# Token scatters without a pace, and the experts' padding as indirect transfers from GpSimd, in a graph-attention and mixture-of-experts kernel

## The chip, the cores and the metric

The kernel runs on one core of a Trainium2 chip. The metric is the device time of one execution in microseconds. The program is one launch that holds both layers.

## The reference, cut to what matters

```python
# x: (16, 512, 256) f32, adj: (16, 512, 512) i32
# 1. per batch: h = layernorm(x); 8 heads of 32; scores masked by adj; softmax; c = attn @ v
#    gate = sigmoid(concat(c, h) @ Wg.T + bg);  x = x + gate * h + (1 - gate) * c
# 2. over all 8192 tokens: h = layernorm(x)
w, idx = jax.lax.top_k(jax.nn.softmax(flat @ router_w), 2)      # 8 experts, 2 for each token
w = w / jnp.sum(w, axis=-1, keepdims=True)
cw = jnp.zeros((n, E)).at[jnp.arange(n)[:, None], idx].add(w)
y = einsum(silu(einsum(flat, Wg)) * einsum(flat, Wu), Wd)       # for each expert, 256 -> 512 -> 256
out = einsum('ne,enh->nh', cw, y) + silu(flat @ Sg) * (flat @ Su) @ Sd
x = x + out
```

## The kernel before, in words

All five engines run instruction streams written out by hand, which meet only through semaphores. The first layer goes through the 16 batches of 512 tokens in loop steps `b` from -1 to 17. A step has 32 positions `p` (8 heads by 4 tiles of 128 queries), and in each position an engine does its share of the score pipeline for batch `b` and some side work: the projections of batch `b + 1` (`pre`), the gate, the sum `x1` and the second layer norm of batch `b - 1` (`post`), and the routing of batch `b - 2` (`late`). `UNIT_AT`, `DVE_AT`, `POOL_AT` and `SCATTER_AT` say at which position each piece of side work stands. A position lasts some 1.7 us.

Routing of a batch: VectorE (DVE) picks the two best experts of each token and, with a running count for each expert, works out a row in `xg_dram` for each of the token's two copies (`place`, position 14, which ends with `idx`, L820). GpSimd (POOL) then sends the normalised tokens `xn2`, with weights, expert and token number in four extra columns, to these rows: eight indirect transfers `scatter(A, j)` (L923) of 128 rows of 260 floats. `xg_dram` has a region of 8192 + 512 rows for each of the 8 experts and 512 more rows (`UNUSED`). After the scatters POOL computes `rstd2` (position 24, L960) and writes the next batch's `xn2` (position 25, L966), which must wait until the scatters have read the old one. In steps 2 to 15 each scatter is held back until the score matmul of its own position has run.

The second layer runs in blocks of 512 tokens, four quarters `q` to a block: 16 blocks of the shared expert (n = 0 to 15), then 39 routed ones (seven of them of 256 tokens). The first blocks are interleaved with the last steps of attention (`seam`). While the shared blocks run, DVE turns the counts of tokens into tables: how many blocks each expert needs, and where each routed block starts (`count_blocks` in block 7, `split_blocks` and `locate_blocks` in block 8, `tables` in block 9, `half_tables` in block 10). Each small operation adds to the semaphores `s_k` or `s_tb`; `TB_N` of the latter says that the tables are there.

An expert's last block usually reaches past its last token. So the 512 rows behind each expert's tokens are filled with `pad`: zeros, and token numbers that point to 512 spare rows behind the output. In the kernel before, SP does this in blocks 10 to 13, two experts in each: it reads the row from `ends` into a register and issues one transfer of 520 KB (L1292). SP's queue also issues all other loads and stores of the layer, in the order of `body(n)`: the weights and tokens of the next block, then the padding, then, after a wait for the previous block's `yb`, its store and the load of `x1b`. Ahead of the first routed load (in `body(15)`) SP waits for all scatters (`s_scat`) and all padding (`s_tail`):

```python
                            sp.wait_ge(s_scat, nb * 2 * NT * 16)
                            sp.wait_ge(s_tail, experts * 16)
                            sp.wait_ge(s_pad, 32)
```

POOL in this layer sets up a few index ramps, sends the scatters of the last batch, and from block 17 on adds each routed block's result `yb` to `out` by accumulating indirect transfers (L1188).

Of the kernel before, what the change touches and what calls it, by code (L numbers as in the profile page):

```python
# [6 lines left out]
P = 128  # L7
# [3 lines left out]
I32 = mybir.dt.int32  # L11
U32 = mybir.dt.uint32
ALU = mybir.AluOpType
# [15 lines left out]
DVE_AT = {"choose": 3, "mark": 4, "weigh": 6, "place": 14, "stat": 8, "var": 12, "bias0": 4, "bias1": 16, "gate": 19,  # L29
          "x1": 20, "stat2": 21, "var2": 23}  # L30
POOL_AT = {"diff": 8, "x1": 10, "rstd": 12, "xn": 13, "rstd2": 24, "xn2": 25}
SCATTER_AT = {16 + j: j for j in range(8)}

SEAM_BANKS = {"L0": 5, "M0": 5, "C0": 4, "C1": 5, "R0": 4, "Z0": 5, "Z1": 4, "Z2": 5, "Z3": 4, "X0": 5, "X1": 4}
LAST_BANKS = {"L0": 5, "M0": 4, "R0": 5}
# [30 lines left out]
def attention_phase(nc, sems, held, banks, x, adj, wqkv, wgate, bg, router_w, xn_dram, x1_dram, xt2_dram, xg_dram,  # L66
# [26 lines left out]
    if True:  # L93
# [806 lines left out]
        def pool(pool):  # L900
# [26 lines left out]
            def at(b, p):  # L927
                par, att, pre, post = flags(b)
                B, A = b + 1, b - 1
                if p in SCATTER_AT and 2 <= b <= NB:  # L930
                    if att:
                        pool.wait_ge(s_full, b * POS + p)
                        pool.nop().then_inc(s_held_pool, 1)
                    scatter(b - 2, SCATTER_AT[p])
                if pre and p == POOL_AT["rstd"]:
                    pool.wait_ge(s_stat, B * (2 * NT + 1) + 2 * NT + 1)
                    pool.wait_ge(s_xn, B * NT)
                    pool.tensor_tensor(rstd[:, :], vr[:, :], mhalf[:, :], ALU.pow).then_inc(s_rstd, 1)
                if pre and p == POOL_AT["xn"] and not first(b):
                    pool.wait_ge(s_rstd, B + 1)  # L940
                    pool.nop().then_inc(s_held_pool, 1)
                    for i in range(NT):
                        pool.tensor_scalar(xn[:, i, :], xn[:, i, :], mv[:, i, 0:1], rstd[:, i:i + 1],
                                           ALU.subtract, ALU.mult).then_inc(s_xn, 1)
                if post and p in (POOL_AT["diff"], POOL_AT["x1"]):

                    pool.wait_ge(s_norm, A * 2 + 2)
                    pool.wait_ge(s_xp, A * 32 + 32)
                    if p == POOL_AT["diff"]:
                        pool.wait_ge(s_mix, A * 2)  # L950
                        pool.tensor_tensor(diff[:, :, :], xnp[:, :, :], c_tok[:, :, :],
                                           ALU.subtract).then_inc(s_d, 1)
                    else:
                        pool.wait_ge(s_st, A * 32)
                        pool.wait_ge(s_xn2, A * NT)
                        pool.tensor_tensor(x1[:, :, :], xp[:, :, :], c_tok[:, :, :],
                                           ALU.add).then_inc(s_d, 1)
                if post and p == POOL_AT["rstd2"]:
                    pool.wait_ge(s_stat2, A * (2 * NT + 1) + 2 * NT + 1)
                    pool.tensor_tensor(rstd2[:, :], vr2[:, :], mhalf[:, :], ALU.pow).then_inc(s_rstd2, 1)  # L960
                if post and p == POOL_AT["xn2"]:
                    pool.wait_ge(s_rstd2, A + 1)
                    pool.wait_ge(s_scat, A * 16 * 2 * NT)
                    pool.nop().then_inc(s_held_pool, 1)
                    for i in range(NT):
                        pool.tensor_scalar(xn2[:, i, 0:D], x1[:, i, :], mv2[:, i, 0:1], rstd2[:, i:i + 1],  # L966
                                           ALU.subtract, ALU.mult).then_inc(s_xn2, 1)
# [6 lines left out]
def ffn_phase(nc, sems, held, banks, att, w_dram, xt2_dram, x1_dram, xg_dram, out, ident, msum, s_scat, nb, slots,  # L974
# [49 lines left out]
    if True:  # L1024
        def sb(name, shape, dt=F32):
            return held.enter_context(nc.sbuf_tensor(name, shape, dt))
# [65 lines left out]
        hef = sb("hef", [P, NHALF])  # L1092
        htab_e = sb("htab_e", [P, NHALF], I32)
        htab_r = sb("htab_r", [P, NHALF], I32)
        tstart = sb("tstart", [P, experts])
        ends = sb("ends", [P, experts], I32)
        own = sb("own", [P, 1])
        wa = sb("wa", [P, NT])
        wb = sb("wb", [P, NT])
# [38 lines left out]

        TB_N = 20
        TH_N = 15  # L1140
        K0 = 9
        K1 = K0 + 8
        TK = 5
        SW = 1

# [15 lines left out]
        def pool(pool, scatter):  # L1161
# [2 lines left out]
            pool.iota(ki[:, :], [[BLOCK, MAXB]], base=0, channel_multiplier=0).then_inc(s_k, 1)  # L1164
            pool.iota(ei[:, :], [[1, experts]], base=0, channel_multiplier=0).then_inc(s_k, 1)
            pool.iota(ji[:, :], [[1, NL]], base=0, channel_multiplier=0).then_inc(s_k, 1)
            pool.iota(padi[:, :], [[P, NT]], base=TOKENS, channel_multiplier=1).then_inc(s_k, 1)
            pool.iota(si[:, :], [[-1, NHALF]], base=NHALF, channel_multiplier=0).then_inc(s_k, 1)
            pool.iota(oi[:, :, :], [[0, NPAIR], [HB, 2]], base=0, channel_multiplier=0).then_inc(s_k, 1)

            for j in range(2 * NT):
                scatter(nb - 1, j)

            def add(n, s, first):

# [21 lines left out]
        def sync(sp):  # L1197
# [48 lines left out]
            def body(n):  # L1246
# [16 lines left out]
                if after is not None:  # L1263
# [5 lines left out]
                    if after:  # L1269
                        load_shared(n + 1, 1 - s)  # L1270
                    else:
                        if isinstance(n, int) and n == SH - 1:

                            sp.wait_ge(s_scat, nb * 2 * NT * 16)
                            sp.wait_ge(s_tail, experts * 16)
                            sp.wait_ge(s_pad, 32)
                        if not before:
                            sp.wait_ge(s_tk, (n - SH) * TK)
                            sp.nop().then_inc(s_held_sp, 1)
                        load_routed(n + 1, 1 - s)  # L1280
                if n == HALF_TABLES:
# [3 lines left out]
                                 pad[:, :, 0:D]).then_inc(s_pad, 16)  # L1285
                    sp.dma_start(xg_dram[UNUSED:UNUSED + BLOCK].rearrange("(q p) d -> p q d", p=P),
                                 pad[:, :, :]).then_inc(s_pad, 16)
                if HALF_TABLES <= n < HALF_TABLES + experts // 2:

                    for e in range(2 * (n - HALF_TABLES), 2 * (n - HALF_TABLES) + 2):  # L1290
                        row = sp.value_load(ends[0:1, e:e + 1], min_val=0, max_val=(experts - 1) * region + TOKENS)
                        sp.dma_start(xg_dram[bass.ds(row, BLOCK)].rearrange("(p q) d -> p q d", q=NT),  # L1292
                                     pad[:, :, :]).then_inc(s_tail, 16)
                if before:

                    for j in range(2):
# [147 lines left out]
        def vector(dve):  # L1444
# [84 lines left out]
            def count_blocks():  # L1529
# [8 lines left out]
                dve.tensor_copy(of[:, :, :], oi[:, :, :]).then_inc(s_k, 1)  # L1538
                dve.tensor_copy(ef[:, :], ei[:, :]).then_inc(s_k, 1)
                dve.tensor_copy(jf[:, :], ji[:, :]).then_inc(s_k, 1)  # L1540
                dve.tensor_copy(pad[:, :, WT], padi[:, :]).then_inc(s_k, 1)
                dve.memset(ones_e[:, :], 1.0).then_inc(s_k, 1)
                dve.wait_ge(s_k, K1)
# [42 lines left out]
            def tables():  # L1586
# [5 lines left out]
                dve.tensor_tensor(ge1[:, :, :], ge0[:, :, :], over(ef[:, :], [P, NL, experts], "p (o e) -> p o e"),  # L1592
                                  ALU.mult).then_inc(s_k, 1)
                dve.wait_ge(s_k, K1 + 6)
                dve.tensor_reduce(tef[:, :], ge1[:, :, :], AX_X, ALU.add).then_inc(s_k, 1)
                chain(dve.tensor_reduce(jr[:, :], rows[:, :, :], AX_X, ALU.add))
                dve.wait_ge(s_k, K1 + 7)
                chain(dve.tensor_tensor(trf[:, :], trf[:, :], jr[:, :], ALU.add))
                chain(dve.tensor_copy(tab_r[:, :], trf[:, :]))
                dve.tensor_copy(ends[:, :], tstart[:, :]).then_inc(s_k, 1)  # L1600
                dve.wait_ge(s_k, K1 + 8)
                chain(dve.tensor_copy(tab_e[:, :], tef[:, :]))
                assert step[0] == TB_N, step

# [197 lines left out]
```

## Time and profile before

| | |
|---|---|
| runs | 1840.01, 1840.35, 1845.24 us |
| median | 1840.35 us |
| profiled execution | 1845.24 us |
| its span, first to last instruction | 1843.5 us |
| mean granted TensorE clock | 0.985 of full speed |
| busy: PE, weight loads, DVE, ACT, POOL | 1739.2, 1459.3, 1272.6, 1101.4, 654.2 us |
| attention alone | to about 885 us |
| shared blocks alone | about 1020 to 1165 us |

The profile is of the slowest of the three runs. Its busy times overlap one another. A stretch in which PE is busy throughout is set by PE; work of another engine there costs something only when PE comes to wait for it.

### The profile page before, as it was taken

To read this page: it belongs to the slowest core of one execution; us is meant where nothing else is said; L and a number is where in the kernel's file an instruction comes from. 1 tells how busy PE (TensorE), PEld (TensorE's weight loads), DVE (VectorE), ACT (ScalarE), POOL (GpSimd) and SP (SyncE) were. 2 spreads that over 40 slices of the span, in tenths; PEclk is the share of its full clock that TensorE was granted. 3 is DMA by queue.
4 is the path that set the end of the run, shared out by engine and by line. 5 is a ranking of instruction groups with operands and counts; after the bars stand their busy time and mean duration, and the time that the engine had idled before them with its cause. 6 is when DMAs were issued, how large, how long until landed. Compare 5 with 4: busy or idle time off the path is not lost. (4 is left out here: it accounts for less than half of the span.)

```text
span 1843.5 us, 36156 instructions
## 1 busy us (share of the span) xinstructions
PE 1739.2 (94%) x12613; PEld 1459.3 (79%) x12613; DVE 1272.6 (69%) x3153; ACT 1101.4 (60%) x2509; POOL 654.2 (35%) x479
## 2 busy tenths in 40 slices
PE   5999999899999999999799999999999999999996
PEld 4677777677777777777587888788888988898986
DVE  5667777777776777777554564577778777877773
ACT  4888888888888888888533333233444443434442
POOL 0135444345544444553230100014433343344334
PEclk8999999999999999999899999999999999999998
DMA  5444565555455555555232354346546556555553
GB/s 148 132 141 130 159 171 169 151 155 149 146 166 161 164 164 156 148 147 166 81 104 92 115 172 149 127 161 166 167 139 171 137 163 167 161 165 162 135 151 38
DMA packets 140947, 269.21 MB, mean 146 GB/s; under 512 B 15072, under 2 KB 92256, under 8 KB 135776
## 3 DMA queue, kind: packets, MB, share of 16 engines
q1 hardware_dynamic: 113760, 230.45, 40.6%
q0 software_dynamic: 26592, 35.67, 9.5%
q8 instruction: 103, 1.69, 0.4%
q10 hardware_dynamic: 416, 0.79, 0.2%
q14 instruction: 76, 0.62, 0.1%
HBM read 141.99 MB, written 74.52 MB: 117 GB/s over the span
## 5 line engine op out<-in xcount | busy, mean ns | idle before, releaser
L836 DVE CUSTOM_DVE_ANT_0 pf<-bank,bias_q 128x512 f32<-128x512 f32 x512 | 348.0, 687 | 207.2 <-PE bank L480 194.3
L1188 POOL DMA_INDIRECT out_x<-yb,ix x142 | 245.1, 1726 | 570.8 <-ACT yb L1412 465.9
L609 ACT ACTIVATE pf<-pf,nmax 128x512 f32<-128x512 f32 x512 | 373.4, 729 | 50.5 <-DVE nmax L836 45.4
L1424 ACT ACTIVATE ah<-am 128x512 fp32r<-128x512 f32 (+1 forms) x220 | 133.1, 605 | 441.2 <-DVE am L1492 439.7
L1323 PE MATMUL bank<-xh,wh 128*128 128x512 f32 (+1 forms) x880 | 337.0, 383 | 0.9 <-ACT pt L597 0.9
L490 PE MATMUL bank<-ident,pf 128*128 128x128 f32 x2048 | 312.6, 275 | 26.0 <-ACT pt L597 25.3
L1324 PE MATMUL bank<-xl,wh 128*128 128x512 f32 (+1 forms) x880 | 336.3, 382 | 0.0
L1325 PE MATMUL bank<-xh,wl 128*128 128x512 f32 (+1 forms) x880 | 336.2, 382 | 0.0
L490 PEld LDWEIGHTS bank<-ident,pf 128*128 128x128 f32 x2048 | 252.5, 141 | 82.6 <-issue 35.8
L597 ACT ACTIVATE pt<-bank 128x512 f32<-128x512 f32 x512 | 307.2, 600 | 12.9 <-PE bank L490 12.8
L480 PE MATMUL bank<-stack 96*128 96x512 f32 x512 | 237.1, 463 | 31.4 <-DMA stack<-qk 16.6
L1495 DVE TENSOR_TENSOR al<-am,ah 128x512 fp32r<-128x512 f32 (+1 forms) x220 | 146.7, 667 | 147.7 <-ACT ah L1424 144.2
L1323 PE MATMUL bank<-wh,ah 128*128 128x256 f32 x824 | 236.3, 287 | 1.5 <-issue 1.5
L1324 PE MATMUL bank<-wl,ah 128*128 128x256 f32 x824 | 232.8, 282 | 0.0
L1325 PE MATMUL bank<-wh,al 128*128 128x256 f32 x824 | 232.8, 282 | 0.0
L1492 DVE TENSOR_TENSOR am<-sg,bank 128x512 f32<-128x512 f32 (+1 forms) x220 | 142.9, 649 | 114.9 <-PE bank L1325 110.1
L923 POOL DMA_INDIRECT xg_dram<-xn,idx x128 | 142.9, 1116 | 152.5 <-DVE idx L820 78.7
L1325 PEld LDWEIGHTS bank<-xh,wl 128*128 128x128 f32 x880 | 166.5, 189 | 34.1
L1323 PEld LDWEIGHTS bank<-xh,wh 128*128 128x128 f32 x880 | 166.7, 189 | 33.6 <-issue 1.7
L1324 PEld LDWEIGHTS bank<-xl,wh 128*128 128x128 f32 x880 | 166.9, 190 | 31.7
L1422 ACT ACTIVATE sg<-bank 128x512 f32<-128x512 f32 (+1 forms) x220 | 124.8, 567 | 96.4 <-PE bank L1325 93.7
L480 PEld LDWEIGHTS bank<-stack 96*128 96x128 f32 x512 | 97.8, 191 | 83.9 <-issue 29.2
(209 smaller groups left out, 3147.6 us busy)
## 6 DMA issues: line engine op xcount, KB each, us to landing
raw<-in_w_all SPq DMA_DIRECT2D x39, 1536.0 KB, 6.8
stack<-qk SPq DMA_DIRECT2D x378, 128.0 KB, 2.4
xb<-xg_dram SPq DMA_DIRECT2D x32, 520.0 KB
adj_i<-in_adj SPq DMA_DIRECT2D x32, 512.0 KB, 5.1
xn<-in_x SPq DMA_DIRECT2D x16, 512.0 KB, 6.4
xn_dram<-xn SPq DMA_DIRECT2D x16, 512.0 KB
xp<-in_x SPq DMA_DIRECT2D x16, 512.0 KB, 6.7
xnp<-xn_dram SPq DMA_DIRECT2D x16, 512.0 KB, 7.9
```

The source lines that it names most:

```text
L480: pe.matmul(S[p % 2][:, :], stack[0:SR, hd, 0, P * tq:P * tq + P], stack[0:SR, hd, 1, :], start=True, stop=True).then_inc(s_full, 1)
L490: last = pe.transpose(T[ep % 2][:, P * kt:P * kt + P], pf[ep % RING][:, P * kt:P * kt + P], ident[:, :])
L597: act.activation(pt[r][:, j, :, P * (tq % 2):P * (tq % 2) + P], T[ep % 2][:, :].rearrange("p (k q) -> p k q", q=P), ACT.Copy).then_inc(t_f ...
L609: act.activation(pf[i][:, :], pf[i][:, :], ACT.Exp, bias=nmax[:, i:i + 1], scale=-1.0, accum_out=den[:, g, tq, j:j + 1]).then_inc(p_exp, 1)
L836: dve.tensor_tensor_reduce(pf[r][:, :], S[p % 2][:, :], bias_q[1 - par][:, tq, :], -SCALE, -3.0 * MASKED, ALU.add, ALU.min, nmax[:, r:r + ...
L923: pool.indirect_dma_start(out=xg_dram, out_offset=bass.IndirectOffsetOnAxis(ap=idx[:, i, k:k + 1], axis=0), in_=xn2[:, i, :], in_offset=No ...
L1188: pool.indirect_dma_start(out=out, out_offset=bass.IndirectOffsetOnAxis(ap=ix[n % RING][:, i:i + 1], axis=0), in_=yb[s][:, i, :], in_offse ...
L1323: pe.matmul(out_, lh, rh, start=first, stop=False)
L1324: pe.matmul(out_, lh, rl, start=False, stop=False)
L1325: return pe.matmul(out_, ll, rh, start=False, stop=last)
L1492: dve.tensor_tensor(am[m % 2][:, 0:cols], sg[m % 2][:, 0:cols], UB[m % 2][:, 0:cols], ALU.mult).then_inc(s_am, 1)
L1495: dve.tensor_tensor(al[s][:, m, 0:cols], am[m % 2][:, 0:cols], f32(ah[s][:, m, 0:cols]), ALU.subtract).then_inc(s_al, 1)
```

## The change

It has two parts. The eight scatters of a batch stand at positions 17 to 22 (two, two, one, one, one, one) and no longer wait for a score matmul. And the rows behind each expert's tokens are written by POOL: DVE makes a table `tidx` of their row numbers (8 experts by 4 tiles, for 128 partitions), and POOL, behind the last batch's scatters and a wait for the tables, sends 32 indirect transfers of 128 rows. The eight transfers of SP and the register loads ahead of them are gone; its wait counts 32 transfers. `pad` and what is written for each row stay, but for which of the 512 rows gets which spare token number.

```diff
-SCATTER_AT = {16 + j: j for j in range(8)}
+SCATTER_AT = {17: [0, 1], 18: [2, 3], 19: [4], 20: [5], 21: [6], 22: [7]}
...
-                if p in SCATTER_AT and 2 <= b <= NB:
-                    if att:
-                        pool.wait_ge(s_full, b * POS + p)
-                        pool.nop().then_inc(s_held_pool, 1)
-                    scatter(b - 2, SCATTER_AT[p])
+                if p in SCATTER_AT and (2 <= b <= NB if isinstance(b, int) else True):
+                    for j in SCATTER_AT[p]:
+                        scatter(b - 2, j)
...
+        toff = sb("toff", [P, experts, NT], I32)
+        tofff = sb("tofff", [P, experts, NT])
         tstart = sb("tstart", [P, experts])
-        ends = sb("ends", [P, experts], I32)
+        tidx = sb("tidx", [P, experts, NT], U32)
...
+            pool.iota(toff[:, :, :], [[0, experts], [P, NT]], base=0, channel_multiplier=1).then_inc(s_k, 1)
...
             for j in range(2 * NT):
                 scatter(nb - 1, j)
+
+            pool.wait_ge(s_tb, TB_N)
+            for e in range(experts):
+                for q in range(NT):
+                    pool.indirect_dma_start(
+                        out=xg_dram, out_offset=bass.IndirectOffsetOnAxis(ap=tidx[:, e, q:q + 1], axis=0),
+                        in_=pad[:, q, :], in_offset=None).then_inc(s_tail, 16)
...
-                            sp.wait_ge(s_tail, experts * 16)
+                            sp.wait_ge(s_tail, experts * NT * 16)
...
-                if HALF_TABLES <= n < HALF_TABLES + experts // 2:
-
-                    for e in range(2 * (n - HALF_TABLES), 2 * (n - HALF_TABLES) + 2):
-                        row = sp.value_load(ends[0:1, e:e + 1], min_val=0, max_val=(experts - 1) * region + TOKENS)
-                        sp.dma_start(xg_dram[bass.ds(row, BLOCK)].rearrange("(p q) d -> p q d", q=NT),
-                                     pad[:, :, :]).then_inc(s_tail, 16)
...
+                dve.tensor_copy(tofff[:, :, :], toff[:, :, :]).then_inc(s_k, 1)
...
+                dve.tensor_tensor(tofff[:, :, :], tofff[:, :, :],
+                                  over(tstart[:, :], [P, experts, NT], "p (e o) -> p e o"), ALU.add).then_inc(s_k, 1)
...
-                dve.tensor_copy(ends[:, :], tstart[:, :]).then_inc(s_k, 1)
-                dve.wait_ge(s_k, K1 + 8)
+                dve.tensor_copy(tidx[:, :, :], tofff[:, :, :]).then_inc(s_k, 1)
+                dve.wait_ge(s_k, K1 + 9)
```

`K0`, `K1` and the waits on `s_k` are raised by the operations added.

## Rows read from the trace of the kernel before

**Rows 1.** The page, part 1, whole kernel: busy us (share) xinstructions.

```profile
...
PE 1739.2 (94%) x12613; PEld 1459.3 (79%) x12613; DVE 1272.6 (69%) x3153; ACT 1101.4 (60%) x2509; POOL 654.2 (35%) x479
...
```

**Rows 2.** Stretches; columns are in the first row.

```profile
...
core 0: us, PE busy (x) PEld busy (x) DVE busy (x) ACT busy (x) POOL busy (x), PEclk, DMA share, GB/s
590.00:604.00 14.00, 13.73 (x120) 11.49 (x119) 10.21 (x24) 12.10 (x30) 9.03 (x9) 1.00 0.40 143
1076.00:1118.00 42.00, 42.00 (x237) 36.64 (x237) 23.13 (x50) 14.02 (x24) 0.00 (x0) 1.00 0.57 187
1084.00:1140.00 56.00, 56.00 (x318) 49.02 (x317) 28.67 (x56) 20.37 (x34) 0.00 (x0) 1.00 0.55 192
...
```

**Rows 3.** Waits of PE, 54 to 900 us: us in total, times, longest.

```profile
...
PE bank L480 <- DMA stack<-qk: 6.9, 15, 1.2
...
PE bank L400 <- POOL xn L966: 0.3, 1, 0.3
```

**Rows 4.** POOL in order of time, one batch: start, duration, [idle before <-releaser].

```profile
...
590.18 1.09 POOL L923 DMA_INDIRECT xg_dram<-xn,idx  x1 [0.18 <-issue]
...
596.92 1.92 POOL L923 DMA_INDIRECT xg_dram<-xn,idx  x1 [0.30 <-issue]
...
602.59 0.96 POOL L923 DMA_INDIRECT xg_dram<-xn,idx  x1 [0.30 <-issue]
606.01 1.04 POOL L960 TENSOR_TENSOR rstd<-vr,mhalf 128x4 f32<-128x4 f32 x1 [2.46 <-DVE vr L740]
607.30 4.85 POOL L966 TENSOR_SCALAR xn<-x,mv,rstd 128x256 f32<-128x256 f32 x4 [0.24 <-POOL rstd L960]
...
```

**Rows 5.** Waits of POOL over the span.

```profile
...
POOL xg_dram L923 <- PE bank L480: 35.2, 30, 1.2
...
```

**Rows 6.** VectorE (DVE) in order of time, a batch, the seam, shared blocks.

```profile
...
596.78 1.22 DVE L875 SCALAR_TENSOR_TENSOR diff<-z,diff 128x1024 f32<-128x1024 f32 x1
...
942.63 1.22 DVE L875 SCALAR_TENSOR_TENSOR diff<-z,diff 128x1024 f32<-128x1024 f32 x1
...
1046.95 0.69 DVE L1492 TENSOR_TENSOR am<-sg,bank 128x512 f32<-128x512 f32 x1 [0.34 <-PE bank L1325]
...
1076.46 0.17 DVE L1600 CAST ends<-tstart 128x8 int32<-128x8 f32 x1
...
1080.59 0.69 DVE L1492 TENSOR_TENSOR am<-sg,bank 128x512 f32<-128x512 f32 x1 [1.22 <-PE bank L1325]
...
```

**Rows 7.** Instructions by tile (diff): ns min/median/max, first and last start.

```profile
...
L875 DVE SCALAR_TENSOR_TENSOR diff<-z,diff x16: 1219/1219/1222, 109.1 to 942.6; 128x1024 f32<-128x1024 f32 x16
L880 DVE SCALAR_TENSOR_TENSOR x<-diff,x x16: 1212/1266/1269, 111.5 to 945.8; 128x1024 f32<-128x1024 f32 x16
...
```

**Rows 8.** POOL in order of time, from the seam on.

```profile
...
938.40 0.98 POOL L923 DMA_INDIRECT xg_dram<-xn,idx  x1 [6.52 <-issue]
...
942.24 1.31 POOL L923 DMA_INDIRECT xg_dram<-xn,idx  x1 [0.31 <-issue]
...
1012.71 1.09 POOL L923 DMA_INDIRECT xg_dram<-xn,idx  x1 [51.49 <-DVE idx L820]
...
1021.94 0.96 POOL L923 DMA_INDIRECT xg_dram<-xn,idx  x1 [0.30 <-issue]
1226.32 1.86 POOL L1188 DMA_INDIRECT out_x<-yb,ix  x1 [203.42 <-ACT yb L1412]
...
```

**Rows 9.** Groups of DVE's instructions, 1011 to 1023 us (busy, mean ns, idle).

```profile
...
L1495 DVE TENSOR_TENSOR al<-am,ah 128x512 fp32r<-128x512 f32 x3 | 2.1, 693 | 2.1 <-issue 1.4 <-ACT ah L1424 0.7
...
```

**Rows 10.** SP's issues in order of time.

```profile
...
609.71 8.45 SPq L303 DMA_DIRECT2D stack<-qk  x12
...
1084.05 2.39 SPq L1292 DMA_DIRECT2D xg_dram<-pad  x2
...
1166.71 0.37 SPq L1221 DMA_DIRECT2D xb<-xg_dram  x1
```

**Rows 11.** DMA issues by line: KB each, median us to landing.

```profile
...
out_x<-yb,ix POOLq DMA_INDIRECT x142, 7.3
...
```

More of the change, by code:

```diff
@@ L1140, in ffn_phase @@
         TH_N = 15
-        K0 = 9
-        K1 = K0 + 8
+        K0 = 10
+        K1 = K0 + 9
         TK = 5
@@ L1594, in tables @@
                 dve.wait_ge(s_k, K1 + 6)
+                dve.tensor_tensor(tofff[:, :, :], tofff[:, :, :],
+                                  over(tstart[:, :], [P, experts, NT], "p (e o) -> p e o"), ALU.add).then_inc(s_k, 1)
                 dve.tensor_reduce(tef[:, :], ge1[:, :, :], AX_X, ALU.add).then_inc(s_k, 1)
                 chain(dve.tensor_reduce(jr[:, :], rows[:, :, :], AX_X, ALU.add))
-                dve.wait_ge(s_k, K1 + 7)
+                dve.wait_ge(s_k, K1 + 8)
                 chain(dve.tensor_tensor(trf[:, :], trf[:, :], jr[:, :], ALU.add))
                 chain(dve.tensor_copy(tab_r[:, :], trf[:, :]))
-                dve.tensor_copy(ends[:, :], tstart[:, :]).then_inc(s_k, 1)
-                dve.wait_ge(s_k, K1 + 8)
+                dve.tensor_copy(tidx[:, :, :], tofff[:, :, :]).then_inc(s_k, 1)
+                dve.wait_ge(s_k, K1 + 9)
                 chain(dve.tensor_copy(tab_e[:, :], tef[:, :]))
```

## The prediction, made before the changed kernel was run

> **What bounds the kernel now.** I read the page first for the busy shares. TensorE (PE) is busy for 1739.2 us of a span of 1843.5 us [rows 1], so only what opens or closes one of its gaps can move the time. The table of stretches comes next, to see how full PE is exactly where the change acts. During one batch's scatters (590 to 604 us) it is busy 13.73 of 14 us. In the shared blocks in which the padding is written it is busy 42.00 of 42 and 56.00 of 56 us [rows 2]. The chain of waits of PE over the attention batches says what its gaps there are made of: the largest that a transfer ends are 6.9 us in 15 waits for `stack` [rows 3]. GpSimd (POOL) ends 0.3 us of them, once, with the rewritten `xn2`; none is for a scatter or for padding. The reader is to see that both edits act where PE has almost no gap to give, and that they can cost only by making something late.
>
> **Scatters: the pace is taken off, the order stays.** Between position 13 (xn) and position 24 (rstd2) POOL has no other work, so moving the eight scatters from 16 to 23 into 17 to 22 changes no order on its queue. What goes is a wait for a score matmul and a nop ahead of each: 14 batches (b = 2 to 15) by 8, 112 of each. They ended POOL's idle time 30 times and for 35.2 us in all [rows 5]. In the batch shown the first scatter starts at 590.18 and the last at 602.59, ending at 603.55 [rows 4]. Without pace the last batch's run at the end of the kernel is the form that the change makes everywhere: starts 1012.71 and 1021.94, seven intervals, 1.32 us each [rows 8]. From 590.18 that puts the eighth start at 599.4. One of them also falls on VectorE's `diff` operation at 596.78 [rows 6], beside which the scatter at 596.92 took 1.92 us instead of 0.96 [rows 4]; with that 0.96 us the last scatter ends near 601.3, 2.2 us earlier than now.
>
> Who gains from these 2.2 us? POOL's next work, rstd2, started at 606.01 after an idle 2.46 us that VectorE's `vr` ended. The rewriting of the scatters' source (L966) began 0.24 us after rstd2, so it did not wait for their landing either [rows 4]. The idle time becomes about 4.7 us and the end stays. Gain: 0. If VectorE were not the later one, POOL would still be ahead of it, so a loss here needs another place.
>
> That place would be VectorE itself, which shares the time with more densely packed scatters. The row that I weigh is `diff<-z,diff`, 16 times, 1219 to 1222 ns, with scatters beside it or not; `x<-diff,x` goes from 1212 to 1266 ns [rows 7]. At 942.24 a scatter had started first, VectorE's `diff` began at 942.63, without a wait, and took its usual 1.22 us; the scatter took 1.31 [rows 6, 8]. So POOL pays and VectorE does not, beyond 0.054 us. In the densest run of scatters the `al<-am,ah` operation, two inputs in SBUF, had a mean of 693 ns [rows 9]. Cost: 14 by 0.054, 0.8 us at most and on an engine that waits for PE. I take 0; the bounds are 0 and, if each batch had one VectorE operation blocked for a whole scatter, 14 x 0.96 = 13.4 us.
>
> The Trainium skill, "SBUF — State Buffer", section "Who interferes with whom", says that of a VectorE operation in a two-port mode, or with two SBUF inputs beside a GpSimd reader, and a GpSimd operation, the one that starts first holds the shared port pair and the other fully blocks. The long scatter at 596.92 agrees with it [rows 4]; the `diff` at 942.63 does not show the other direction [rows 6]. By the rule the sum would be up to the 13.4 us of the upper bound, by the rows 0.
>
> **Padding behind the experts moves from SP to POOL.** Eight transfers of 520 KB on SP, two per block with their register loads, become 32 indirect ones of 128 rows on POOL, the same 4.26 MB. On SP the pair at 1084.05 takes 2.39 us [rows 10] and then SP waits for the block's `yb` anyway: removing four such pairs gives 0, since the wait behind them ends no sooner. Were SP late with the next block's loads, each pair would have cost up to its 2.39 us, 9.6 us in all; PE's full stretches [rows 2] say that it was not.
>
> On POOL they start once the tables are there: the `ends` cast at 1076.46 stands for `tidx`, and `tab_e` follows; with the added work I put the release at 1077.2 [rows 6]. Nothing else is on POOL between the last scatter at 1021.94 and the first accumulation at 1226.32 [rows 8], so they have 149 us before anything queued behind them is late. 32 x 1.32 = 42.2 us, last issue over by 1119.4. I let the last take 7.3 us to land, the median of the accumulating indirect transfers [rows 11]: 1126.7. Who waits is SP, ahead of the first routed load, issued at 1166.71 [rows 10]. Margin 40 us. Bounds: an issue of 0.96 + 0.30 us (40.3 us in all) below; above, the accumulating form's 1.86 + 0.30 [rows 8], 69.1 us, with a gap as that of 6.52 us ahead of 938.40 [rows 8] after every eighth, 26.1 us more: 1077.2 + 95.2 + 7.3 = 1179.7, which is 13 us late. I take the plain scatter's row because it is the same operation with the same 1040-byte rows.
>
> The Trainium skill, "DMA: Bandwidth & Descriptors", section "Anatomy of one DMA — SWDGE (gpsimd) path", fits one such transfer at 2.0 us plus its bytes by 436 GB/s, and section "Issuing engine by pattern" gives plain stores to Sync. By that fit, as an estimate of 2.3 us for each and one after another, 32 of them would need 74 us and be done at about 1151, still ahead of the load.
>
> The transfers' load on the DMA engines: 42.2 us for 4.26 MB is 101 GB/s on top of the blocks' own. Before, the same bytes lay on 1084 to 1140 at 192 GB/s in all, and PE was busy 56.00 of 56 us [rows 2]. Cost 0.
>
> **VectorE's small edits.** One more cast in block 7, one more addition in block 9, and a cast of 32 instead of 8 columns. A like cast takes 0.17 us [rows 6]: some 0.2 us in each block. Behind the counting VectorE then had 0.34 us to wait for PE (1046.95), behind the tables 1.22 us (1080.59) [rows 6]. They are hidden; with that cover gone they would cost 0.4 us together. One more iota on POOL falls into idle time before 1012.71.
>
> **Sum.** 0 (pace) + 0 (VectorE beside the burst) + 0 (SP relieved) + 0 (padding on POOL) + 0 (small edits). Against the profiled execution, 1845.24 us with a span of 1843.5, that is 1845.2 again. This execution was the slowest of the three shown, 4.9 us above their median, and my number is for the median: 1840.4 us.
>
> **Rivals.**
> 1. Faster: the scatters clear the DMA engines sooner and the `stack` loads land earlier. They are issued from 609.71 on [rows 10]. A paced scatter that ends on POOL at 603.55 and lands 7.3 us later would still be in flight then, to 610.9; in a burst it would be gone by 608.6. For it: the overlap of 1.2 us goes. Against: it is small, and the PE stalls for `stack` come to 6.9 us in all. If they all went: 1833.5. Chance 0.09.
> 2. Slower, by the shared port: one VectorE operation per batch blocked for a scatter, and passed on to PE. 1840.4 + 13.4 = 1853.8. For it: more scatters per us beside VectorE's large operations. Against: [rows 6, 7, 9], and VectorE's slack. Chance 0.06.
> 3. Slower, on the other side of the forecast by one place, SP's wait ahead of the first routed load: padding that lands after 1166.71. It decides from (1166.71 - 7.3 - 1077.2) / 32 = 2.57 us per indirect transfer, twice the row. At 3.0 us each it would be 14 us, 1854; at the bound above, 1853. Chance 0.05.
> 4. The pace hardly acts now, so that edit does nothing at all: only 30 of 112 paced scatters waited. This gives the forecast's time too.
>
> **The numbers.** 0.80 for the forecast (with rival 4), 0.09, 0.06 and 0.05 for rivals 1 to 3. A measurement of this kernel tells about 0.3%, 5.5 us, from no change. The forecast's own range is 1837 to 1844: the runs shown reach from 1840.0 to 1845.2. The outer range is 1834 to 1849, most of the way to rivals 1 to 3, which leaves out their far ends. Faster 0.09, same 0.80, slower 0.11.
>
> **What would show it.** In the changed profile: the eight scatters of a batch start 1.3 us apart, one of them of 1.9 us, and the last ends near 601; rstd2 still ends an idle time that `vr` ends, now of 4 to 5 us; successive batches keep their distance; `diff` on VectorE keeps its 1219 ns. 32 indirect transfers of `pad` on POOL from 1077 to about 1119; PE busy for the whole of 1076 to 1160; the first routed load is again issued 4 us after the `yb` of its block. Wrong if PE shows a gap beside the scatters that it has not now, if the pads' spacing is over 2.57 us, or if VectorE's large operations lengthen.

## The result: 4.6% slower

| | before | after |
|---|---|---|
| median | 1840.93 us | 1926.66 us |
| lowest to highest, 4 runs each | 1840.01 to 1845.24 | 1923.04 to 1932.9 |
| span of the profiled execution | 1843.5 us | 1922.2 us |
| mean granted TensorE clock | 0.985 | 0.968 |

The ratio is 1.046 with a 95% interval of 1.0443 to 1.0478. The change cost 86 us where I had forecast none. The page of the kernel after, its span and part 1:

```profile
span 1922.2 us, 36029 instructions
...
PE 1765.3 (92%) x12613; PEld 1468.7 (76%) x12613; DVE 1274.3 (66%) x3155; ACT 1104.5 (57%) x2509; POOL 672.8 (35%) x512
...
```

Compared with [rows 1], only GpSimd has more work, 33 instructions and 19 us of it. PE has 26 us more of busy time with the same 12613 matmuls, and the span is 78.7 us longer. So PE stood still, and ran at a lower clock in places. GpSimd's order of time (start, duration, idle time before and what ended it), one batch and the padding:

```profile
...
560.48 1.08 POOL L923 DMA_INDIRECT xg_dram<-xn,idx  x1 [0.18 <-issue]
...
569.72 0.96 POOL L923 DMA_INDIRECT xg_dram<-xn,idx  x1 [0.31 <-issue]
580.50 1.04 POOL L958 TENSOR_TENSOR rstd<-vr,mhalf 128x4 f32<-128x4 f32 x1 [9.82 <-DVE vr L740]
...
639.17 1.05 POOL L958 TENSOR_TENSOR rstd<-vr,mhalf 128x4 f32<-128x4 f32 x1 [9.81 <-DVE vr L740]
...
```

```profile
...
1067.52 1.09 POOL L923 DMA_INDIRECT xg_dram<-xn,idx  x1 [49.87 <-DVE idx L820]
...
1132.02 1.28 POOL L1178 DMA_INDIRECT xg_dram<-pad,tidx  x1 [54.35 <-DVE tab_e L1607]
1133.61 0.96 POOL L1178 DMA_INDIRECT xg_dram<-pad,tidx  x1 [0.31 <-issue]
...
1172.30 0.96 POOL L1178 DMA_INDIRECT xg_dram<-pad,tidx  x1 [0.30 <-issue]
1307.60 1.61 POOL L1196 DMA_INDIRECT out_x<-yb,ix  x1 [134.34 <-ACT yb L1414]
...
```

Both edits do nearly what was forecast of them on GpSimd: the eight scatters are 1.3 us apart and take 10.2 us from start to end, where [rows 4] has 13.4, and the 32 transfers of padding are 1.27 us apart and over by 1173.3. But the next rstd2 comes 9.82 us after the last scatter, not 4.7, and one rstd2 follows the other after 58.7 us (580.50 to 639.17). Before they were 53.9 us apart, 606.01 [rows 4] and 659.93. The last batch's first scatter stands at 1067.52 instead of 1012.71 [rows 8]: 54.8 us are lost by then. The first accumulation stands at 1307.60 instead of 1226.32 [rows 8]: 81.3 us by then.

The stretches around the two runs of transfers show where; the columns are those of [rows 2]:

```profile
...
core 0: us, PE busy (x) PEld busy (x) DVE busy (x) ACT busy (x) POOL busy (x), PEclk, DMA share, GB/s
561.00:575.00 14.00, 11.12 (x91) 8.20 (x90) 6.92 (x14) 8.90 (x23) 7.54 (x8) 0.88 0.32 115
...
1132.00:1148.00 16.00, 16.00 (x89) 13.76 (x87) 8.69 (x20) 5.96 (x10) 12.50 (x12) 1.00 0.80 256
1148.00:1174.00 26.00, 9.73 (x24) 6.02 (x24) 2.91 (x12) 0.00 (x0) 19.30 (x20) 0.57 0.30 106
1174.00:1184.00 10.00, 8.43 (x22) 5.99 (x23) 3.26 (x5) 2.67 (x5) 0.00 (x0) 0.58 0.49 153
...
```

From 1132 to 1148 PE is full beside the padding, as forecast. From 1148 to 1174, with the same transfers going on, it runs 24 matmuls in 26 us, ACT none at all, and the DMA engines are busy for 0.30 of the time at 106 GB/s. In the stall and in the 10 us behind it the granted clock is down, at 0.57 and 0.58 of full speed, near the lower of its two levels; beside the scatters it is 0.88. PE in order of time, in a batch and in the padding's run:

```profile
...
567.41 0.48 PE L480 MATMUL bank<-stack 96*128 96x512 f32 x1
570.43 0.63 PE L490 MATMUL bank<-ident,pf 128*128 128x128 f32 x4 [2.54 <-issue]
...
```

```profile
...
1147.80 0.37 PE L1327 MATMUL bank<-wh,al 128*128 128x256 f32 x1
1149.19 0.28 PE L1325 MATMUL bank<-wh,ah 128*128 128x256 f32 x1 [1.02 <-issue]
1149.91 0.28 PE L1326 MATMUL bank<-wl,ah 128*128 128x256 f32 x1 [0.44 <-issue]
...
1172.54 0.58 PE L1326 MATMUL bank<-xl,wh 128*128 128x512 f32 x1 [1.52 <-issue]
1174.64 0.59 PE L1327 MATMUL bank<-xh,wl 128*128 128x512 f32 x1 [1.52 <-issue]
1176.05 0.59 PE L1325 MATMUL bank<-xh,wh 128*128 128x512 f32 x1 [0.82 <-issue]
1176.74 0.79 PE L1326 MATMUL bank<-xl,wh 128*128 128x512 f32 x1
1177.44 0.79 PE L1327 MATMUL bank<-xh,wl 128*128 128x512 f32 x1
...
```

The gaps read "<-issue": PE waited for nothing that the profile shows, neither a transfer nor a semaphore of another engine. PE's matmuls, one to three at a time, then mostly start 0.7, 1.4 or 2.1 us after the ones before. Some 3 us after the end of the last transfer (1173.26) they follow one another again. The view of PE's waits over the attention batches (us, times, longest) names the same thing at the top, where before the largest transfer wait was the item that I had picked [rows 3]:

```profile
...
PE bank L490 <- issue: 29.2, 13, 2.6
...
PE bank L480 <- DMA stack<-qk: 8.2, 15, 1.3
...
```

29.2 us in 13 gaps of up to 2.6 us: about 2.5 us in each of the batches 3 to 13, at the same matmul, 7.4 us after the batch's first scatter; the rest are smaller. These gaps are about half of the 54.8 us. The other half is not split up here; the lower clock behind each gap is part of it. VectorE is not what suffered; its operations kept their durations [rows 7]:

```profile
...
L875 DVE SCALAR_TENSOR_TENSOR diff<-z,diff x16: 1219/1220/1222, 109.0 to 998.9; 128x1024 f32<-128x1024 f32 x16
...
```

### The profile page after: what moved, and what is told of

Its sections match the earlier page's. It is cut to its first block and busy times, and to the rows that moved or that the text cites. A ratio compares the mean times of both kernels' runs of the same rounds, so it can differ in the third digit from the quotient of the medians.

```text
span 1922.2 us, 36029 instructions
## 1 busy us (share of the span) xinstructions
PE 1765.3 (92%) x12613; PEld 1468.7 (76%) x12613; DVE 1274.3 (66%) x3155; ACT 1104.5 (57%) x2509; POOL 672.8 (35%) x512
## 5 line engine op out<-in xcount | busy, mean ns | idle before, releaser
L490 PE MATMUL bank<-ident,pf 128*128 128x128 f32 x2048 | 315.1, 276 | 55.5 <-issue 29.2
L923 POOL DMA_INDIRECT xg_dram<-xn,idx x128 | 129.6, 1012 | 119.5 <-DVE idx L820 76.6
```

Source lines behind the costliest of these rows:

```text
L490: last = pe.transpose(T[ep % 2][:, P * kt:P * kt + P], pf[ep % RING][:, P * kt:P * kt + P], ident[:, :])
```

## The experiments

Theory A: an unbroken run of indirect transfers on GpSimd stops PE's own issue after a while, until the run ends or pauses. Theory B: their traffic of small rows on the DMA engines holds up what PE needs. The kernel before was run again beside each set; its medians were 1843.84, 1842.39, 1844.14, 1843.03 and 1842.46 us. Ratios are to it.

### Which part costs what

**Scatters only.** The kernel before with the new `SCATTER_AT` and the scatter code of the diff, padding on SP.

> The kernel before with one part of the change: the scatters stand at their new positions and have lost their pace; the padding stays on SP. In the changed kernel's trace the last batch's first scatter starts 54.8 us later than before (1067.5 against 1012.7), so both theories expect 1841 + 55 = 1896 us. Theory A (a long unbroken run of indirect transfers on GpSimd stops TensorE's own issue after some 7 us): a gap of about 2.5 us that nothing releases, 7.4 us after the first scatter of each of the batches 3 to 13, and a granted clock below 1 behind it. If the two parts only hurt together it would stay near 1841.

1900.04 us, ratio 1.0314 (1.0294 to 1.0334): 56 us more. PE's `issue` gaps are there as in the whole change, 28.6 us in 13.

**Padding only.** The changed kernel with the scatters under their pace again.

> The changed kernel with the scatters put back under their pace: only the padding is new. The rest of the loss of span is 78.7 - 54.8 = 24 us; both theories expect 1841 + 24 = 1865 us, all of it between the tables and the first routed block, with TensorE nearly idle from some 16 us after the first of the 32 transfers until the last.

1870.49 us, 1.0145 (1.0127 to 1.0162): 26.7 us more. 56 and 26.7 make 83 of the 86 us. The two parts are two cases of one thing, and each stands alone.

### The run or the traffic

**Padding paced.**

```diff
             for e in range(experts):
                 for q in range(NT):
+                    if q % 2 == 0:
+                        pool.wait_ge(u_full, (TABLES + 1) * MT + 2 * e + q // 2)
+                        pool.nop().then_inc(s_held_pool, 1)
                     pool.indirect_dma_start(
```

> As the kernel with the padding only, but GpSimd sends the 32 transfers in pairs, one pair for each quarter of the blocks 10 to 13 (a wait for the up-projection of that quarter ahead of each pair). The same transfers, rows, queue and semaphores, spread over some 67 us instead of 41. Theory A (it is the unbroken run): no gap of TensorE there, 1841 us within 5. Theory B (small-row traffic of the indirect transfers on the DMA engines holds up what TensorE needs): the traffic is the same, spread by a factor of 1.6, so a good part of the 24 us stays, 1850 to 1860.

1841.47 us, 0.9992 (0.9979 to 1.0005). The same 32 transfers, no loss. The trace shows what the pace made of them:

```profile
...
1084.77 0.96 POOL L1183 DMA_INDIRECT xg_dram<-pad,tidx  x1 [0.53 <-issue]
...
1112.87 0.96 POOL L1183 DMA_INDIRECT xg_dram<-pad,tidx  x1 [5.82 <-PE bank L1332]
...
```

Within a block the pairs stand only some 0.5 us apart instead of 0.3; the real pauses are those of about 6 us after each six or eight transfers. The experiment also shows that what else belongs to the padding part (VectorE's additions, the index ramp, SP's relief) is worth nothing that can be measured.

**The same small rows from SP.**

```diff
-                        sp.dma_start(xg_dram[bass.ds(row, BLOCK)].rearrange("(p q) d -> p q d", q=NT),
-                                     pad[:, :, :]).then_inc(s_tail, 16)
+                        tail = xg_dram[bass.ds(row, BLOCK)].rearrange("(q p) d -> p q d", q=NT)
+                        for q in range(NT):
+                            sp.dma_start(tail[:, q, :], pad[:, q, :]).then_inc(s_tail, 16)
```

with all eight experts in block 10.

> The kernel before, but SP sends the padding as 32 transfers of 128 rows of 1040 bytes, all one behind another in block 10, as densely as it can issue. The same rows and sizes on the DMA engines as in the changed kernel's burst, and denser, but no work for GpSimd. Theory A (GpSimd's run of indirect transfers): no loss, 1841 us within 5. Theory B (traffic): TensorE stalls as with the burst, 1860 to 1870.

1844.08 us, 0.9997 (0.9984 to 1.0009). SP's issues in order of time:

```profile
...
1081.73 23.17 SPq L1294 DMA_DIRECT2D xg_dram<-pad  x32
...
```

32 transfers of the same rows within 23 us, denser than GpSimd's 41, and no loss. Theory B falls.

### What of the run matters

The next kernels are the kernel before, with all its padding on SP, and an extra run on GpSimd behind the wait for the tables, into a tensor that nobody reads:

```diff
+            pool.wait_ge(s_tb, TB_N)
+            for k in range(64):
+                pool.indirect_dma_start(
+                    out=scratch, out_offset=bass.IndirectOffsetOnAxis(ap=xi[:, k:k + 1], axis=0),
+                    in_=pad[:, k % NT, :], in_offset=None).then_inc(s_extra, 16)
```

**Twice the length**, 64 as shown.

> The kernel before, with nothing of the change, and in addition a run of 64 indirect transfers of 128 rows of pad from GpSimd into a scratch tensor that nobody reads, behind the wait for the tables, with a fixed index ramp: twice the run of the changed kernel's padding, 81 us. In the kernel with the padding only, a run of 40.6 us cost 26.7 us, with TensorE's stall from about 17 us after its start to its end. Theory A (the stall holds on for as long as the run does): 81 - 17 + 3 = 67 us more than before, about 1910 us. Theory B' (TensorE loses a fixed amount that comes from the first 32, a queue that fills once): about 1870 us.

1916.02 us, 1.0385 (1.0354 to 1.0415): 73.6 us more than before. The run is 41 us longer than the padding's and costs 47 us more. The stall has no end of its own; 26 matmuls in 62 us, at the lower clock:

```profile
...
core 0: us, PE busy (x) PEld busy (x) DVE busy (x) ACT busy (x) POOL busy (x), PEclk, DMA share, GB/s
1096.00:1158.00 62.00, 11.95 (x26) 7.17 (x25) 4.50 (x19) 1.04 (x3) 47.15 (x49) 0.50 0.29 105
...
```

**Sixteen rows instead of 128** (`xi[0:16, ...]`, `pad[0:16, ...]`, 32 transfers).

> The kernel before with an added run of 32 indirect transfers from GpSimd into the scratch tensor, each of 16 rows instead of 128: the same instructions, an eighth of the rows. If the stall follows GpSimd's time in such instructions, it depends on their duration: unchanged durations of 0.96 us give 1868 us. If it follows the number of rows (descriptors, packets): 1842 us within 5.

1875.43 us, 1.0165 (1.0126 to 1.0203). The transfers' durations, and PE's stretch in the run:

```profile
...
L1182 POOL DMA_INDIRECT scratch<-pad,xi x32: 831/839/1353, 1075.5 to 1113.7; - x32
...
```

```profile
...
1075.00:1090.00 15.00, 14.76 (x79) 12.63 (x79) 6.17 (x11) 3.18 (x6) 11.12 (x12) 1.00 0.74 247
1092.00:1114.00 22.00, 3.95 (x11) 2.96 (x12) 4.49 (x19) 2.27 (x4) 16.27 (x19) 0.55 0.06 14
...
```

An eighth of the rows takes 0.84 us each instead of 0.96 and stalls PE just as much, with the DMA engines at 0.06 and 14 GB/s. It is not the amount of data, rows or packets.

**Plain transfers**, `pool.dma_start(scratch[...], pad[...])` without an index: 32 of 128 rows, then 96 of 16 rows.

> The kernel before with an added run of 32 plain transfers (no index) from GpSimd, the same 128 rows of pad each, into the scratch tensor, one behind another. If it is the writing of transfers by GpSimd as such that stops TensorE, and such a transfer keeps GpSimd as long: about 1868 us. If it is the indirect form: 1842 us within 5. If plain ones are shorter on GpSimd, the run ends before the 17 us that TensorE went on in the kernel with the padding only, and the time is that of before as well; the durations in the trace tell this apart.

> The kernel before with an added run of 96 plain (not indirect) transfers of 16 rows from GpSimd into the scratch tensor, one behind another. The run of 32 plain ones took 0.54 us each and was over after 17 us, when a stall would only have begun; this one lasts some 50 us. If any long run of transfers from GpSimd stops TensorE: 1842 + about 37 us, 1879. If it takes the indirect form: 1842 us within 5, with TensorE busy throughout.

1842.45 us, 0.9997 (0.9981 to 1.0013), and 1844.04 us, 1.0001 (0.999 to 1.0012). The first run ended after 17 us and decides nothing; the second:

```profile
...
L1182 POOL DMA_DIRECT2D scratch<-pad x96: 487/487/594, 1073.9 to 1119.4; - x96
...
```

```profile
...
1076.00:1116.00 40.00, 40.00 (x221) 34.76 (x220) 20.71 (x44) 14.94 (x25) 40.00 (x84) 1.00 0.77 231
...
```

GpSimd is busy for 40.00 of 40 us and PE as well. The 96 plain transfers go through the same DMA queue of GpSimd as the indirect ones and put the same 32 packets each on it (the page's `q0 software_dynamic` has 29664 packets here, 27616 with the 32 indirect transfers of 16 rows, 26592 before). A run of the same length of plain transfers costs nothing: it takes the indirect form.

### Pauses

**A memset and a wait for it** on GpSimd after each transfer of the extra run, after every second, after every fourth:

```diff
+                if k % 4 == 3:
+                    pool.memset(idle[:, :], 0.0).then_inc(s_idle, 1)
+                    pool.wait_ge(s_idle, k // 4 + 1)
```

> The kernel before with an added run of 32 indirect transfers of 128 rows into the scratch tensor, each followed by a memset of 128x512 on GpSimd and a wait for it (GpSimd's own, no other engine's). GpSimd is busy throughout, but not with transfers for some 0.9 us of every 2.2. Theory A (it is the unbroken run of transfers, pauses let TensorE go on): 1842 us within 5. Theory C (what counts is that GpSimd never comes to a wait for another engine; its semaphore waits are what lets others go on): 1868 us or more.

> The kernel before with an added run of 32 indirect transfers into the scratch tensor and one memset and wait (0.8 us) after every second transfer: 2.5 us of transfers, 0.8 us of pause. After every fourth it took 1860.7 us, after every one 1844.9. With pauses of this share I expect 1842 us within 5; if the loss falls in proportion to the pauses' share, about 1850 us.

> The kernel before with an added run of 32 indirect transfers into the scratch tensor, as in the run with pauses, but with one memset and wait (0.8 us) after every fourth transfer instead of every one: 5 us of transfers, 0.8 us of pause, 48 us in all. If such a pause is enough for TensorE to take what it needs for the next 6 us: 1842 us within 5. If it falls behind a little each time: between 1845 and 1865 us. If short pauses do nothing at this share: 1870 us.

After each: 1844.85 us, 1.0005 (0.9988 to 1.0021). After every second: 1842.98 us, 1.0009 (0.9994 to 1.0024). After every fourth: 1860.72 us, 1.0099 (1.0069 to 1.0128), 17.7 us more, where the runs of 32 without any pause cost 26.7 us (the padding) and 33 us (16 rows). A pause is 0.82 us: memset 0.54, wait 0.28. So 2.5 us of transfers with 0.8 us of pause are free, 5 us with 0.8 us cost half to two thirds of the whole.

**Two runs of sixteen** in the paced padding (a wait only at e = 0 and e = 4).

> As the kernel with the padding paced in pairs, but in two unbroken runs of 16 transfers, at the start of block 10 and of block 12, 20 us each with over 10 us between them. Theory A, with the onset at 16 to 17 us as in the run of 32: each run stalls TensorE for its last 3 to 4 us and costs some 5 us with the clock, 1842 + 10 = 1852 us, against 26.7 us more for one run of 32. If the loss goes with the number of transfers: 1869 us. If runs of 20 us are free: 1842 us.

1863.79 us, 1.0103 (1.0083 to 1.0123): about 20 us, not 10. PE's first gaps come 10.9 and 13.6 us into the runs, earlier than in the run of 32 (16.2); the section on what PE runs out of comes back to it.

**Scatters in two runs of four**, at positions 17 and 20, then at 16 and 21:

```diff
-SCATTER_AT = {16 + j: j for j in range(8)}
+SCATTER_AT = {17: [0, 1, 2, 3], 20: [4, 5, 6, 7]}
...
-                    scatter(b - 2, SCATTER_AT[p])
+                    for j in SCATTER_AT[p]:
+                        scatter(b - 2, j)
```

> The kernel before with the scatters in two unbroken runs of four (positions 17 and 20, each run held back by the score matmul of its position) instead of eight single ones: about 5 us of transfers, some 2 us of pause, 5 us. In the kernel with the scatters only, TensorE stopped 7.4 us after the start of an unbroken run of eight. Theory A (the stall comes only when a run outlasts some 7 us here, and a pause starts the count afresh): no stall, 1842 us within 5. If pauses of 2 us do not start it afresh, or if closeness alone hurts: most of the 57 us of the kernel with the scatters only stays.

> The kernel before with the scatters in two unbroken runs of four, at positions 16 and 21, each run held back by the score matmul of its position. The first starts behind xn at once, as before, and the second has to wait, some 3 us after the first is over. If a pause lets TensorE catch up (theory A): 1842 us within 5. If what counts is eight transfers within some 12 us, pause or not: 1865 us or more.

The first took 1878.07 us, 1.0177 (1.0159 to 1.0196), and its trace says that it was no test of a pause:

```profile
...
611.03 1.55 POOL L923 DMA_INDIRECT xg_dram<-xn,idx  x1 [1.35 <-PE bank L480]
612.89 0.97 POOL L923 DMA_INDIRECT xg_dram<-xn,idx  x1 [0.30 <-issue]
614.16 0.97 POOL L923 DMA_INDIRECT xg_dram<-xn,idx  x1 [0.30 <-issue]
615.43 0.96 POOL L923 DMA_INDIRECT xg_dram<-xn,idx  x1 [0.30 <-issue]
616.70 1.82 POOL L923 DMA_INDIRECT xg_dram<-xn,idx  x1 [0.30 <-issue]
...
```

The first run was held back by 1.35 us, and the wait ahead of the fifth scatter (616.70) was met when GpSimd came to it: eight in one run. A wait that is already met is no pause. PE's first long gap comes 10.7 us after the first scatter here, later than the 7.4 us above, and it is shorter (us, times, longest):

```profile
...
PE bank L521 <- issue: 9.9, 8, 1.3
...
```

The second took 1852.37 us, 1.0056 (1.0036 to 1.0075):

```profile
...
598.15 0.96 POOL L923 DMA_INDIRECT xg_dram<-xn,idx  x1 [0.30 <-issue]
602.08 0.96 POOL L923 DMA_INDIRECT xg_dram<-xn,idx  x1 [2.97 <-PE bank L480]
...
```

With 2.97 us between the runs no `issue` gap above 0.3 us is left on PE, yet rstd2 to rstd2 is 54.6 us instead of 54.0 in the mean of twelve batches, 7 us in all. What these are made of stays open.

**A pause of GpSimd's own.** The scatters without pace, with the memset and the wait after every second one.

> The kernel with the scatters only (no pace, no wait for TensorE), with a memset of 128x512 on GpSimd and a wait for it after every second scatter: runs of two with 0.8 us between. Theory A: 1842 us within 5, though nothing ties GpSimd to TensorE. If it is the tie to TensorE's matmuls that keeps the kernel before fast: 1900 us as without the pauses.

1840.28 us, 0.9989 (0.9975 to 1.0002). Nothing ties GpSimd to PE here, and the loss is gone. The pace's wait for a matmul protected the kernel before only through the pauses that it made.

### What PE runs out of

**PE takes more instructions.** The padding only, and in blocks 9 to 11 two nops ahead of every matmul:

```diff
+                if dense[0]:
+                    for _ in range(2):
+                        pe.nop().then_inc(s_dense, 1)
```

> The kernel with the padding only (scatters under their pace), and in blocks 9 to 11 TensorE has two nops more for each matmul, so that it takes twice as many instructions in the same time; they compute nothing. Theory A1 (TensorE lives on instructions that it holds already and gets new ones only slowly while the run lasts): the stall begins after about half the time, 8 to 9 us instead of 16 to 17, and moves slower still, so the loss goes from 27 us to 35 or more, 1878 us and up. Theory A2 (something that fills or empties with time or with GpSimd's transfers, whatever TensorE does): the onset stays at 16 to 17 us, 1870 us plus what the nops cost by themselves, which the trace shows ahead of the run.

> The control of the kernel with the dense TensorE stream: the same nops in blocks 9 to 11, but the padding in pairs, one for each quarter of blocks 10 to 13. Theory A: no stall; what is above 1842 us is the price of the nops themselves. In the trace of the dense kernel the clock fell to its lower level beside the nops ahead of any stall, so I expect 10 to 25 us, 1852 to 1867, and the stall's own part of the 1907.6 us is the rest, 40 us or more.

1907.55 us, 1.034 (1.032 to 1.0361), and the control with paced padding 1877.01 us, 1.0187 (1.0155 to 1.0219). The nops cost 34 us by themselves, more than I allowed for, and the stall's own part is 30.5 us: little more than the 26.7 without nops, where theory A1 asked for 40 or more. The onset misses both theories: PE's first long gap comes 13.7 us into the run, where A1 asked for 8 to 9 and A2 for 16 to 17. Each row below reaches from about the start of a run to PE's first gap (columns as in [rows 2]): padding only, the run of 16 twice, and the dense kernel.

```profile
...
1076.00:1092.00 16.00, 15.94 (x89) 13.73 (x88) 7.98 (x15) 5.84 (x10) 12.32 (x13) 1.00 0.82 254
...
```

```profile
...
1086.00:1097.00 11.00, 11.00 (x71) 9.92 (x71) 6.59 (x23) 4.14 (x7) 8.45 (x9) 1.00 0.73 248
1129.00:1143.00 14.00, 13.84 (x83) 12.12 (x82) 5.52 (x9) 4.14 (x7) 10.69 (x11) 1.00 0.31 112
...
```

```profile
...
1078.00:1091.00 13.00, 12.77 (x39) 10.91 (x38) 2.34 (x4) 0.60 (x1) 9.95 (x11) 0.51 0.40 123
...
```

Matmuls and weight loads together are 177 in 16 us, 142 in 11 us, 165 in 14 us, and 77 in 13 us to which the nops add two for each of 39 matmuls: 155. The 16-row run gives 158 in 15 us. These counts vary less than the times, but they do not show that a count sets the onset. Beside the nops the matmuls came so much more slowly that PE took 12 instructions per us, against 11 without them, so the experiment did not change the rate that it was to double. And the attention batches fall outside these counts. The rows there, from the first scatter to the first long gap, are the changed kernel's and that of two runs of four (the trace that had eight in one run):

```profile
...
560.48:567.89 7.41, 7.07 (x56) 6.24 (x54) 2.70 (x7) 4.71 (x12) 5.89 (x6) 1.00 0.46 163
...
```

```profile
...
611.03:621.76 10.73, 10.46 (x95) 8.27 (x94) 6.23 (x12) 8.14 (x21) 8.59 (x8) 1.00 0.38 135
...
```

That is 110 in 7.4 us and 189 in 10.7 us, in the same stage. In the kernel before, the last batch's unbroken run of eight in the shared blocks takes 10.2 us [rows 8], with 52 matmuls and 51 loads: it ended before it could show anything. Neither a fixed time nor a fixed number of instructions fits all of these onsets; what sets them stays open.

**Are the instructions fetched late?** The page has a row for it, a DMA queue of the kind `instruction` (packets, MB, share of the 16 engines); this is the kernel after:

```profile
...
q8 instruction: 102, 1.67, 0.4%
...
```

102 packets of 16 KB for PE's 25226 matmuls and loads are one for each 247, and no other engine has so many instructions, so this queue is PE's. The same row for about 2 us around one packet: in the kernel before (1071 to 1073 us), in the padding's stall of the kernel after (1151 to 1153) and in the stall of the run of 64 (1107 to 1109.1):

```profile
...
q8 instruction: 1, 0.02, 3.0%
...
```

```profile
...
q8 instruction: 1, 0.02, 3.9%
...
```

```profile
...
q8 instruction: 1, 0.02, 4.3%
...
```

The packet took 0.96, 1.25 and 1.44 us; outside any stall they take 0.9 to 1.8. So PE's instructions still arrive while the stall lasts, and a new block of them does not end it: the stall goes on for 22 and 50 us behind these two packets. Nor do they come late. From 1126.00 to 1151.61, from one packet to the next with the stall's start between them, PE ran 140 matmuls and 138 loads; undisturbed, in the kernel before from 1137.29 to 1159.18, 133 and 131. In the attention batches the gap comes at the same matmul whether the last packet started 2.5 us or 14 us before it.

The Trainium skill, "Runtime: NRT & Kernel Launch", section "Instruction fetch mechanics", has each engine's sequencer fetch its instructions by its own DMA queue, in blocks of 256, into a store that holds 2048 for PE. The rows agree with the blocks: 16 KB for about 250 instructions. A store of that size running empty would not fit an onset after 110 to 189 instructions, and the packets, which keep in step with PE, do not show it running empty. So, as far as these packets tell, the fetching of its instructions from memory is not what holds PE up; what does, no run here shows. What is shown is the cause outside PE: GpSimd's unbroken run of indirect transfers.

### The whole change, with pauses

Scatters without pace but with the own pause after every second; padding on GpSimd in pairs, one for each quarter of blocks 10 to 13.

> The whole changed kernel, with pauses: the scatters without pace but with a memset of 128x512 on GpSimd and a wait for it after every second one, the padding on GpSimd in pairs, one pair for each quarter of blocks 10 to 13. The two repairs took 1840.3 and 1841.5 us alone. Theory A: nothing is left of the 86 us, 1841 us within 5, and no gain over the kernel before, since both edits act where TensorE had nothing to gain.

1841.03 us, 0.9986 (0.9975 to 0.9998). The 86 us are gone, and with them the change: 0.14% better than before, by an interval that just leaves out 1, is less than the 0.3% that a measurement of this kernel tells from nothing. No kernel of the study beats the one before by more.

## Why the prediction was wrong

- **Pace: right on GpSimd, wrong for the kernel.** The scatters are 1.3 us apart and in the batch shown end 3.2 us earlier (forecast 2.2, with one scatter of 1.9 us that did not come), POOL then waits for `vr`, and no order changed. The term "0 (pace)" measured 56 us. The step that failed is the premise that both edits "can cost only by making something late", and the sentences built on it, "so a loss here needs another place" and "That place would be VectorE itself": I took GpSimd's instructions to touch other engines only through semaphores, transfers and the shared port, and so searched PE's waits for a named producer. PE's issue itself was the place: another engine's work cost PE time although PE waited for none of it.
- **The run as a model.** I called the last batch's run of eight "the form that the change makes everywhere" and took its 1.32 us. I did not ask whether PE beside it was like PE in a batch. It is not: 103 matmuls and loads in 10.2 us there, against 110 in 7.4 us here. A row that shows a form to be harmless shows it for the neighbour's load and the length that it had.
- **VectorE beside the burst: right.** `diff` 1219 to 1222 ns, and the port rule in its other direction again not seen.
- **SP relieved, small edits: right**, 0; the paced padding took 1841.47 us.
- **Padding on POOL: the working right, the cost wrong.** 32 transfers took 41 us (forecast 42.2), were over 75 us before the first routed load was issued (1248.81), and "Cost 0" measured 26.7 us. My bounds were for lateness and DMA load. The fullness of PE on 1084 to 1140 was shown for the eight large transfers of SP, another form from another engine.
- **Rivals.** 1 did not happen (8.2 us of `stack` waits against 6.9). 2 had the sign and the place, the batches, but not the mechanism or the size. 3 did not happen: the spacing was 1.27 us. 4, that the pace hardly acts, was plainly wrong: it made few pauses, and they were what mattered. No rival had the mechanism, and the range ended at 1849.

## What to carry to other kernels

Before you take a wait out of GpSimd's queue, look at what it separates. Here a run of indirect transfers with no pause cost PE its own issue from 7 to 16 us after the run's start, while pauses of 0.8 us after every two transfers, or the same rows from SP, cost nothing. A wait makes a pause only where it is not yet met. Gaps on PE that read "issue" beside a long run on GpSimd are the sign. The DMA share does not warn of it: in the stalls it was 0.30, 0.29 and 0.06.

## What the runs showed of the hardware that was not expected

- 32 indirect transfers on GpSimd without pause (41 us): 26.7 us lost; 64 (82 us): 73.6 us; 32 of 16 rows (39 us): 33 us. 96 plain ones (46 us): none.
- In the stall PE starts matmuls mostly at multiples of about 0.7 us. It recovers some 3 us after the padding's run has ended, and 5 us after the run of 64.
- PE's instructions are still fetched in the stall, a block of 16 KB in 1.25 and 1.44 us, and the stall outlasts their arrival by 22 and 50 us.
- The clock follows: 0.88 over 14 us beside the scatters, 0.57 in the padding's stall and 0.58 for the 10 us behind it, 0.50 from 1096 to 1158 us in the run of 64. Part of each loss is this, and the runs do not separate it.
